# Raw context in the first attention, and one block for the normalised cross attention, in a twelve-stage Perceiver kernel

**Profile.** One profiled execution on the slowest core, in us unless ns is written; L12 is line 12 of the kernel. 1 busy time (PEld: TensorE's weight loads), 2 busy tenths in 40 slices (PEclk: granted clock), 3 DMA queues, 4 the chain that ended last, 5 costly groups with the idle time before them and its releaser, 6 DMA issues. The chain is left out here.

```text
span 5108.6 us, 96623 instructions
## 1 busy us (share of the span) xinstructions
PE 4199.8 (82%) x39298; PEld 3130.2 (61%) x39298; DVE 2779.9 (54%) x5798; ACT 1885.3 (37%) x5127; POOL 310.2 (6%) x562
## 2 busy tenths in 40 slices
PE   6997696699999999999999996459588777877763
PEld 3664486477777777777777774248455576555433
DVE  2334501567667766666676674841267644244447
ACT  1222131244444444444444443113266443344421
POOL 0000101000000000000000000010211000000000
PEclk9998698799999999999999998769799887987876
DMA  3000156201101101101101100028544200000000
GB/s 100 26 18 27 48 193 230 69 26 34 54 26 45 51 26 37 51 30 41 51 24 44 46 26 8 1 89 303 170 150 154 69 0 23 17 25 16 9 0 9
DMA packets 112139, 302.25 MB, mean 59 GB/s; under 512 B 28856, under 2 KB 74616, under 8 KB 87168
## 3 DMA queue, kind: packets, MB, share of 16 engines
q1 hardware_dynamic: 108672, 288.28, 16.5%
q0 software_dynamic: 3072, 8.39, 0.5%
HBM read 281.68 MB, written 14.94 MB: 58 GB/s over the span
## 5 line engine op out<-in xcount | busy, mean ns | idle before, releaser
L2240 ACT ACTIVATE layers_probs<-banks,layers_negmax 128x257 f32<-128x257 f32 x768 | 357.6, 471 | 1073.0 <-DVE layers_negmax L2127 1070.3
L1971 PE MATMUL banks<-ctx_tiles,weights_a 128*128 128x257 f32 x1536 | 406.7, 388 | 0.0
L1977 PE MATMUL banks<-weights_a,ctx_tiles 128*128 128x256 f32 x1536 | 379.0, 379 | 0.0
L2127 DVE TENSOR_REDUCE layers_negmax<-banks 128x2 f32<-128x514 f32 x384 | 262.5, 684 | 116.4 <-PE banks L2032 116.3
L1977 PEld LDWEIGHTS banks<-weights_a,ctx_tiles 128*128 128x128 f32 x1536 | 284.7, 190 | 35.4
L1971 PEld LDWEIGHTS banks<-ctx_tiles,weights_a 128*128 128x128 f32 x1536 | 275.2, 194 | 46.8 <-issue 18.9
L2032 PE MATMUL banks<-layers_KT,layers_qblk 32*64 32x257 f32 x3072 | 256.7, 404 | 12.3 <-ACT layers_probs L2240 9.8
L2040 PE MATMUL banks<-const,layers_probs 128*128 128x128 f32 x1536 | 257.2, 291 | 0.0
L2040 PEld LDWEIGHTS banks<-const,layers_probs 128*128 128x128 f32 x1536 | 163.8, 142 | 150.1 <-issue 150.0
L2107 DVE TENSOR_TENSOR layers_V<-banks,rows_a 128x256 f32<-128x256 f32 x384 | 158.2, 418 | 127.6 <-PE banks L1977 127.5
L2245 ACT COPY layers_pT<-banks 128x512 f32<-128x512 f32 x384 | 223.5, 582 | 3.3 <-PE banks L2040 3.3
(11 more groups left out here) (708 smaller groups left out, 8729.6 us busy)
## 6 DMA issues: line engine op xcount, KB each, us to landing
ctx_tiles<-in_ctx SPq DMA_DIRECT2D x66, 1028.0 KB, 4.9
weights_a<-in_L_w SPq DMA_DIRECT2D x44, 1024.0 KB, 5.3
l2x_B<-positions SPq DMA_DIRECT2D x32, 1280.0 KB, 5.9
weights_b<-in_L_w SPq DMA_DIRECT2D x32, 1024.0 KB, 6.2
weights_c<-in_L_w SPq DMA_DIRECT2D x16, 1024.0 KB, 7.2
weights_b<-in_L_xattn_w SPq DMA_DIRECT2D x12, 1024.0 KB, 7.4
ctx_tiles<-in_ctx_keys SPq DMA_DIRECT2D x32, 256.0 KB, 2.8
weights_c<-in_sa_w SPq DMA_DIRECT2D x24, 256.0 KB, 2.8
```

The costliest lines, as they stand in the source:

```text
L1971: last = mm(o[:, 0:LK], ca_wk[:, c, m * P:(m + 1) * P], E.ctx[:, tile % 2, c, j * LK:(j + 1) * LK], start=c == 0, stop=c == DC - 1)
L1977: last = mm(o[:, 0:D], E.ctx[:, tile % 2, c, first:first + P], ca_wv[:, c], start=c == 0, stop=c == DC - 1)
L2127: v.tensor_reduce(negmax[:, k % 2], ps[:, 0:2, 0:LK], AX.X, ALU.max, negate=True).then_inc(s["max_ready"], 1)
L2240: a(probs[:, cc, j, t], ps[:, t, 0:LK], ACT.Exp, bias=negmax[:, k % 2, t:t + 1], accum_out=totals[:, cc, t, j:j + 1]).then_inc(s["exp_done ...
```

**Starting point.**

- time, median of 3 runs: 5118.76 us (5108.28 to 5119.31)
- profiled execution: its time / its span: 5110.41 / 5108.6 us
- TensorE matmul busy: 4199.8 us (82%)
- VectorE / ScalarE / GpSimd busy: 2779.9 (54%) / 1885.3 (37%) / 310.2 us (6%)
- DMA moved, mean: 302.25 MB, 59 GB/s
- mean granted TensorE clock: 0.902 of full speed
- first and last `l3x_n` written (stage 10): 4409.4, 4773.1 us
- last `l3x_probs` written: 4842.6 us

**Computes.**

```python
# stage 1: 8 heads of 64; k and v join the 32 own rows (x1) and the 257 context rows (x2)
q1 = split_heads(x1 @ Wq1, N1)
k1 = split_heads(x1 @ Wk1, N1)
v1 = split_heads(x1 @ Wv1, N1)
k2 = split_heads(x2 @ Wk2, N2)
v2 = split_heads(x2 @ Wv2, N2)
k = jnp.concatenate([k1, k2], axis=1)
v = jnp.concatenate([v1, v2], axis=1)
sim = jnp.einsum('bihd,bjhd->bhij', q1, k) * scale
attn = jax.nn.softmax(sim, axis=-1)
out = jnp.einsum('bhij,bjhd->bihd', attn, v).reshape(B, N1, h * d)
return out @ Wo + bo
```

```python
# stage 10: 16 heads of 16; q and k are normalised per head
q = (x @ Wq.T + bq).reshape(B, N, H, D).transpose(0, 2, 1, 3)
kv = (y @ Wkv.T + bkv).reshape(B, M, 2, H, D).transpose(2, 0, 3, 1, 4)
k, v = (kv[0], kv[1])
q = _layernorm(q, q_gamma, q_beta) * SCALE
k = _layernorm(k, k_gamma, k_beta)
attn = jax.nn.softmax(jnp.einsum('bhnd,bhmd->bhnm', q, k), axis=-1)
out = jnp.einsum('bhnm,bhmd->bhnd', attn, v).transpose(0, 2, 1, 3).reshape(B, N, C)
return out @ Wproj.T + bproj
```

**Change tried.** Stage 1: the context's keys and values are no longer projected. Each head's queries are multiplied by that head's key weights (`QK`, 256 wide; `Wk2` is loaded transposed), and the scores are taken against the context itself. The probabilities first gather raw context rows (`PC`; the rows are loaded once more, row-major, as `ctx_rows`), and the gathered rows go through the value weights, head by head. The weighting of a sequence moves from the next iteration to the one after. Stage 10: the blocks and the hardware loop become one written-out block of 64 units; the output projection becomes one of the jobs (`Y`).

```diff
-def joint_attention(E, tag, wq, wk, wv, wo, own_w, rows):
+def joint_attention(E, tag, wq, wkT, wv, wo, own_w, rows, ctx_rows):
...
-    first = [("n", 0, "act"), ("q", 0, "dve"), ("k1", 0, "act")]
-    for K in range(2):
-        first += [("K", (K, m), "act") for m in range(M)] + [("V", (K, c), "dve") for c in range(2)] + [("rest", K, "dve")]
-    order = {-1: [first]}
-    for it in range(T + 2):
+    def wide(g, c):
+        return [("QK", (g, c, 0), "act"), ("QK", (g, c, 1), "dve")]
+
+    order = {-1: [[("n", 0, "act"), ("q", 0, "dve")] + wide(0, 0) + wide(0, 1) + [("k1", 0, "act"), ("rest", 0, "dve"), ("rest", 1, "dve")], [], []]}
+    for it in range(T + 3):
         g, r = it // GB, it % GB
         head, middle = [], []
-        if r == 0:
-            head += [("n", g + 1, "act")] if g + 1 < NG else []
-        if r == 1:
-            head += [("q", g + 1, "dve")] if g + 1 < NG else []
-            head += [("y", g - 1, "dve")] if g else []
-        if r == 2 and g + 1 < NG:
-            head += [("k1", g + 1, "act")]
-            middle += [("rest", 2 * g + 2, "dve")]
-        if r == 3 and g + 1 < NG:
-            middle += [("rest", 2 * g + 3, "dve")]
-        if it + 2 < T:
-            head += [("K", (it + 2, m), "act") for m in range(M)]
-            middle += [("V", (it + 2, c), "dve") for c in range(2)]
-        order[it] = [head, middle]
+        if g + 1 < NG:
+            head += {0: [("n", g + 1, "act")], 1: wide(g + 1, 0), 2: wide(g + 1, 1), 3: [("rest", 2 * g + 2, "dve")]}[r]
+            middle += {0: [("q", g + 1, "dve")], 1: [("k1", g + 1, "act")], 2: [], 3: [("rest", 2 * g + 3, "dve")]}[r]
+        if r == 2 and g:
+            middle += [("y", g - 1, "dve")]
+        order[it] = [head, middle, [("PC", it - 1, "dve")] if 0 <= it - 1 < T else []]
...
-        qT, KT = sb("qT", [P, 2, M, P]), sb("KT", [P, 2, GB, M, KS])
-        V, rest = sb("V", [P, 3, 2, 8 * dh]), sb("rest", [P, 3, 8 * dh])
+        qT, KT = sb("qT", [P, 2, M, P]), sb("KT", [P, 2, GB, M, LQ])
+        QK, PC = sb("QK", [P, 2, DC, 2, GB, P]), sb("PC", [P, 2, DC, 2, P])
+        key_rows, rest = sb("key_rows", [P, 3, 2, D]), sb("rest", [P, 3, 8 * dh])
...
-                for g in range(2, NG + 1):
-                    sp.wait_ge(s["job_done"], number["V", (GB * (g - 1) - 1, 1)] + 1)
-                    sp.wait_ge(s["job_done"], number["rest", 2 * (g - 2) + 1] + 1)
-                    load(g)
+                for K in range(T):
+                    if K >= 3:
+                        sp.wait_ge(s["job_done"], number["PC", K - 3] + 1)
+                    sp.dma_start(key_rows[:, K % 3], ctx_rows[K]).then_inc(s[f"rows{K % 3}"], 16)
+                    if K >= GB and K % GB == 1:
+                        g = (K + 3) // GB
+                        sp.wait_ge(s["scores_done"], GB * (g - 1))
+                        load(g)
...
-                    elif kind == "K":
-                        K, m = arg
-                        await_context(K // GB)
+                    elif kind == "PC":
+                        pe.wait_ge(s["copied_act"], arg + 1)
+                        pe.wait_ge(s["copied_dve"], arg + 1)
+                        pe.wait_ge(s[f"rows{arg % 3}"], 16 * (arg // 3 + 1))
                         for c in range(DC):
-                            last = mm(o[:, 0:LK], wk[:, c, m * P:(m + 1) * P], E.ctx[:, K // GB % 2, c, K % GB * LK:(K % GB + 1) * LK], start=c == 0, stop=c == DC - 1)
-                    elif kind == "V":
-                        K, b = arg
-                        at = K % GB * LK + 1 + b * P
-                        for c in range(DC):
-                            last = mm(o, E.ctx[:, K // GB % 2, c, at:at + P], wv[:, c], start=c == 0, stop=c == DC - 1)
+                            for b in range(2):
+                                last = mm(o[:, c * 2 * P:(c + 1) * 2 * P], key_rows[:, arg % 3, b, c * P:(c + 1) * P], pT[:, arg % 2, :, 1 + b], start=b == 0, stop=b == 1)
...
+                def wide_queries(g, c):
+                    n = number["QK", (g, c, 0)]
+                    wait_evacuated(pe, number["q", g])
+                    for t in range(2):
+                        if n + t >= JB:
+                            wait_evacuated(pe, n + t - JB)
+                    for i in range(M):
+                        for t in range(2):
+                            half = slice(dh * t, dh * (t + 1))
+                            last = mm(bank(n + t)[:, i * P:(i + 1) * P], wkT[half, i, c * P:(c + 1) * P], qT[half, g % 2, i], start=True, stop=True)
+                            if i == M - 1:
+                                last.then_inc(s["job_done"], 1)
+
                 def scores(K):
                     g, j = K // GB, K % GB
-                    wait_evacuated(pe, number["K", (K, M - 1)])
-                    wait_evacuated(pe, number["q", g])
+                    for t in range(2):
+                        wait_evacuated(pe, number["QK", (g, 1, t)])
+                    wait_evacuated(pe, number["k1", g])
+                    await_context(g)
                     if K:
                         pe.wait_ge(s["exp_done"], 2 * K)
                     for i in range(M):
                         for t in range(2):
                             half = slice(dh * t, dh * (t + 1))
-                            last = mm(ps[LQ * i:LQ * (i + 1), SCORE + t, 0:KS], qT[half, g % 2, i, LQ * j:LQ * (j + 1)], KT[half, g % 2, j, i], start=True, stop=True)
+                            mm(ps[LQ * i:LQ * (i + 1), SCORE + t, 0:LQ], qT[half, g % 2, i, LQ * j:LQ * (j + 1)], KT[half, g % 2, j, i], start=True, stop=True)
+                    for t in range(2):
+                        for c in range(DC):
+                            last = mm(ps[:, SCORE + t, LQ:KS], QK[:, g % 2, c, t, j], E.ctx[:, g % 2, c, j * LK:(j + 1) * LK], start=c == 0, stop=c == DC - 1)
                     last.then_inc(s["scores_done"], 1)
...
-                    pe.wait_ge(s["copied_act"], K + 1)
-                    pe.wait_ge(s["copied_dve"], K + 1)
-                    wait_evacuated(pe, number["V", (K, 1)])
+                    wait_evacuated(pe, number["PC", K])
                     wait_evacuated(pe, number["rest", K // 2])
                     if K:
-                        pe.wait_ge(s["heads_ready"], K)
+                        pe.wait_ge(s["attn_copied"], K)
                     for t in range(2):
-                        for c in range(3):
-                            k = slice(0, P) if c else slice(0, rows)
-                            for i in range(4):
-                                w = V[:, K % 3, c - 1] if c else rest[:, K // 2 % 3]
-                                last = mm(ps[LQ * i:LQ * (i + 1), HEAD, dh * t:dh * (t + 1)], pT[k, K % 2, t, c, LQ * i:LQ * (i + 1)],
-                                          w[k, dh * (2 * i + t):dh * (2 * i + t + 1)], start=c == 0, stop=c == 2)
+                        for i in range(M):
+                            mm(ps[LQ * i:LQ * (i + 1), HEAD, dh * t:dh * (t + 1)], pT[0:rows, K % 2, t, 0, LQ * i:LQ * (i + 1)],
+                               rest[0:rows, K // 2 % 3, dh * (2 * i + t):dh * (2 * i + t + 1)], start=True, stop=False)
+                        for c in range(DC):
+                            for i in range(M):
+                                last = mm(ps[LQ * i:LQ * (i + 1), HEAD, dh * t:dh * (t + 1)], PC[:, K % 2, c, t, LQ * i:LQ * (i + 1)],
+                                          wv[:, c, dh * (2 * i + t):dh * (2 * i + t + 1)], start=False, stop=c == DC - 1)
...
+                for it in range(-1, T + 3):
+                    head, middle, gathered = order[it]
                     if 0 <= it < T:
                         scores(it)
                     if 0 <= it - 1 < T:
                         pe.wait_ge(s["zeroed"], 3)
                         transposes(it - 1)
-                    for kind, arg, _ in order[it][0]:
-                        job(kind, arg)
-                    if 0 <= it - 1 < T:
-                        values(it - 1)
-                    if it >= 0:
-                        for kind, arg, _ in order[it][1]:
-                            job(kind, arg)
-                    if 0 <= it - 1 < T:
-                        turn(it - 1)
+                    run(head)
+                    if 0 <= it - 2 < T:
+                        values(it - 2)
+                    run(middle)
+                    run(gathered)
+                    if 0 <= it - 2 < T:
+                        turn(it - 2)
...
+                    elif kind == "QK":
+                        g, c, t = arg
+                        last = v.tensor_copy(QK[:, g % 2, c, t].rearrange("p j (i q) -> p j i q", i=M), o.rearrange("p (i j q) -> p j i q", i=M, j=GB))
+                    elif kind == "PC":
+                        last = v.tensor_copy(PC[:, arg % 2].rearrange("p c t x -> p (c t x)"), o)
...
 def context_attention(E, tag, wq, wk, wv, wo, rows, bq, bk, norm, last_v):
...
-    ROUND = 2
...
```

(144 more changed lines are left out.)

505 lines of the change are left out of this document (226 added, 279 removed).

**After the run.** New time over old: 0.9718, so faster.

The kernel takes 4969.52 us (median of 4 runs, 4960.62 to 4975.17) against 5113.52 us before: a ratio of 0.9718, 95% interval 0.9697 to 0.9738, or 144 us less. The profiled execution took 4964.92 us with a span of 4963.1 us.

A forecast was written before the change was run, and what follows sets the result against it. The prediction took TensorE's work and gaps to set the time in both stages. From 5119 us it took 90 for the first attention and 50 for the seams, giving 4979; it forecast 4980 us, between 4935 and 5025.

The forecast's parts named there:

- this mechanism: First attention: TensorE is the limit, so what it no longer does is time; 2.8 us less per sequence, 90 us for 32.
- the projected keys and values: First attention: the removed projections, keys 2.77 + 1.13 us and values 3.70 us, together about 7.1 us per sequence.
- the scores against the context: First attention: scores against the raw context, half the columns of the key job, cost 1.8 us per sequence.
- the gather: First attention: gathering raw context rows, half the columns of the value job, costs 1.8 us per sequence.
- the wide queries: First attention: two calls per four sequences, costing about 0.7 us per sequence.
- the small products: First attention: the remaining small multiplies stay, with no change in time counted.
- the longer chain: First attention: scores to weighted rows takes one iteration more; some 9 us per iteration still covers maxima, exponentials and copies.
- The extra loads of 256 KB per sequence: First attention: the row-major context arrives in time, since DMA is 7% busy.
- the price of the seams: Normalised cross attention: three seams between tiled blocks and a short first one, saving about 50 us together.
- 14 us of a seam: Normalised cross attention: saving put on each of three seams between tiled blocks, before the slow clock is added.
- 3 us of slow clock: Normalised cross attention: added saving per seam; around one seam the granted clock sat at 0.50 for 20 us.
- TensorE's work and its gaps: Both changed stages, including the normalised cross attention: claimed to set the time; no separate size given.

**Why the prediction was nearly right in its sum and wrong in its parts.**

**The main cause of the 144 us is that the first attention is bound by TensorE's columns and now has fewer of them.** With the first attention alone changed the kernel took 4995.38 us, 116 us under the kernel before, ratio 0.9774 (0.9756 to 0.9793). With the gathering products doubled in the changed kernel it rose by 63 us, the next stage began 60 us later, and each sequence took 1.72 us more: what TensorE is given is time. The number of matmul records is 39298 before and after. From 45 us to about the last exponentials of that stage (440 us before, 325 us after) TensorE's busy time fell from 383.0 to 269.4 us, its idle time only from 12.1 to 10.6, and the granted clock was 0.99 and 1.00. So neither the count nor the clock nor a shorter wait did it.

**The forecast named this mechanism but sized it 25 us too low: 90 us, against 114.9 by the traces.** It took the projected keys and values at 7.1 us per sequence and what replaces them at 4.3 us (1.8 for the scores against the context, 1.8 for the gather, 0.7 for the wide queries), and put the change of "the small products" at nothing. From the start of one group of multiplies to the start of the next the traces give these terms. Before:

```profile
250.57 0.27 PE L401 MATMUL banks<-const,l0x_heads 128*128 128x128 f32 x1
250.77 0.72 PE L364 MATMUL banks<-l0x_KT,l0x_qT 64*32 64x289 f32 x16
251.42 0.33 PE L375 MATMUL banks<-const,l0x_probs 128*128 128x128 f32 x1
...
265.21 3.81 PE L335 MATMUL banks<-ctx_tiles,weights_a 128*128 128x257 f32 x16
268.95 0.32 PE L393 MATMUL banks<-l0x_rest,l0x_pT 97*32 97x64 f32 x8
```

The values, whose first record starts at 247.03 us, took 250.57 - 247.03 = 3.54 us and the keys 268.95 - 265.21 = 3.74 us, together 7.28. After, the scores against the context take 204.77 - 202.93 = 1.84 us, the gather 202.51 - 200.78 = 1.73 (1.72 by the doubled run), and the wide queries, two groups of 206.61 - 205.52 = 1.09 us for four sequences, 0.55. The scores against the 32 own keys are the term that was put at nothing: their sixteen records were 289 columns wide, because own and context keys lay side by side, and took 0.65 us; at 32 columns they take 0.22. That makes 7.28 + 0.43 - 1.84 - 1.73 - 0.55 = 3.59 us per sequence, 115 us for 32, where the stage ended 114.9 us earlier. Of the 25 us that the forecast lacked, 14 are the own keys' scores (32 x 0.43); the rest are the keys and values (32 x 0.18), the wide queries (32 x 0.15) and roundings. The Trainium skill (TensorEngine Tiling (Array Packing), Instruction Overhead) says that a multiply has a fixed cost, so that one of a single column takes as long as one of 60. The trace agrees in so far as nine times fewer columns took these small products down only three times.

**That the longer chain would be covered was right.** Weighting a sequence one iteration later, with the gather and its copy in between, left TensorE 98.79 us busy in 100; in that stage it waited 1.8 us in all for transposed probabilities and 0.7 us for gathered rows. The extra loads of 256 KB per sequence landed in 2.6 us (median), and DMA was 16% busy between 200 and 300 us.

**The step that failed is the price of the seams in the normalised cross attention: three at 17 us, 50 us for the stage, against 28.1.** A seam is where one block of two tiles ended and the next began. From the start of the first tiled block to that of the last one it took 331.6 us before, by GpSimd's rows for `l3x_stats` (4440.91 to 4772.49), and the same 48 units took 299.7 us after (4323.60 to 4623.28): 31.9 us, or 10.6 per seam. The preparation of tile 0 gave 2.3 us more, and the last two tiles lost 6.1 us (86.9 to 93.0). The forecast gave no row for its 14 us of a seam and 3 us of slow clock. They are about what a tile's period with a seam (63.5 to 65.2 us) was longer than one without (45.9 to 46.6 us), and that comparison is the wrong one. The tile right after a seam was the cheap one: 45.9 us from its start to the next tile's (4551.18 to 4597.12), with no finishing work of an earlier tile in it. In one block every tile but the first carries that work, and a period is 49.9 to 51.2 us. A part of that is a wait that the forecast did not see: TensorE's fixed order puts the output projection where its operands are not ready, 35.1 us over eight tiles after the change and 24.7 us before, and the clock is low there, 0.66 in 4595 to 4605 us.

**The forecast also took TensorE's work and its gaps as what sets the time of that stage, and missed what made the gaps.** A large part came from VectorE's order: it held the next unit's maxima behind a scaling that waited for ScalarE, 105.4 us of such waiting between the first and the last exponentials after the change and 104.9 before. When the output projection alone was moved two units later, its waits fell from 35.1 to 1.9 us and the stage shortened only from 421.9 to 409.7 us; the waits for exponentials grew from 22.2 to 31.5 us. When the scaling was moved behind the maxima instead, the stage fell to 369.1 us and the kernel to 4918.99 us. The Trainium skill (PSUM — Partial Sum Buffer, Engine vs sequencer instructions) says that the queues of VectorE and ScalarE are strictly first in, first out; the trace agrees, with maxima that start at 4395.55 us on scores that were finished at 4390.4 us. What a seam would have been worth with VectorE's order mended was not run.

So the sum, 139 us against 144, came out close by luck: one term was 25 us too small and the other 22 us too large. How many of the 31.9 us come from the missing barrier and how many from filling the tail was not separated.

**What to carry to other kernels.**

Where TensorE is busy 98% at full clock, count columns, including those of products that seem untouched: a change of operands narrows or widens them too. A seam between blocks is worth only what its neighbours don't already pay, so compare it with a full period of the loop as it will be, not with the cheapest one before. In a stage where TensorE is at 75 to 80%, look first at what an engine's program order holds behind a wait: moving one call was worth 50 us here, more than the whole restructuring of that stage.

**What the runs showed that was not expected.**

Moving VectorE's one call shortened a tile's period from 50 to 51 us to 43 to 44 us. The whole of stage 10 (start to end, length, busy us per engine, clock, DMA) before, after, and with the call moved:

```profile
4409.40:4859.40 450.00, 335.60 (x2624) 231.64 (x2624) 190.75 (x494) 206.23 (x572) 7.45 (x16) 0.81 0.05 19
4294.40:4716.30 421.90, 323.31 (x2624) 230.03 (x2624) 188.73 (x494) 200.93 (x568) 7.46 (x16) 0.83 0.05 18
4301.10:4670.20 369.10, 305.19 (x2624) 219.40 (x2624) 189.53 (x494) 200.49 (x568) 7.46 (x16) 0.87 0.06 21
```

The same 2624 records stand in all three. Moving the call took 34.7 us from TensorE's idle time (98.6 to 63.9) and 18.1 us from its busy time (323.3 to 305.2), with the granted clock up from 0.83 to 0.87: two thirds of the gain were gaps closed, and one third the same multiplies done sooner at a higher mean clock. The block form had gained in the same two ways, 15.8 us of idle and 12.3 us of busy time.

Stages 2 to 9, with the same instructions, took between 3946.6 and 3958.3 us in the profiled executions, so a difference of under 12 us between two traces says nothing unless it is taken within the stage that was changed. The first attention repeats more closely: in the four kernels that share its changed form, stage 2 begins at 345.1 to 348.5 us.
